# Projecting the next batch's q and k one to two steps earlier, stacking them with four loads each, and moving the second normalisation to VectorE

## The diff under test

The tasks of the next batch move: `hT0` from step 9 to the end of step 5, `hT1` from the end of step 9 to step 8, `q` from step 10 to 9, `k` from step 11 to 10. The parts of q are stored as low, high, low (three stores for two), so that each load takes two neighbouring parts: four loads of 256 KB in place of eight of 128 KB, for q and for k. The normalisation and modulation of the second layer norm leave ScalarE and GpSimd: VectorE does them in four operations of 128x256 at the end of step 10 (`modulate`) and four at the end of step 11 (`modulate_end`). VectorE reads the tasks `pr0` and `pr1` before its last bias of the step instead of behind it.

```diff
@@ -79,18 +79,21 @@
 
 STEPS = H
 AUX_PRO = ["hT0", "hT1", "q", "k"]
-AUX_MID = {0: "q1", 1: "k1", 2: "ytr2", 3: "v0", 5: "v1", 6: "ytr3", 7: "yT1", 9: "hT0", 10: "q", 11: "k",
+AUX_MID = {0: "q1", 1: "k1", 2: "ytr2", 3: "v0", 5: "v1", 6: "ytr3", 7: "yT1", 8: "hT1", 9: "q", 10: "k",
            12: "ytr0", 13: "h2T0", 14: "lg", 15: "pos"}
-AUX_END = {6: "yT0", 7: "pr0", 8: "pr1", 9: "hT1", 13: "h2T1", 14: "ytr1"}
+AUX_END = {5: "hT0", 6: "yT0", 7: "pr0", 8: "pr1", 13: "h2T1", 14: "ytr1"}
 POST = ["ytr2", "ytr3", "yT0", "yT1", "pr0", "pr1", "h2T0", "h2T1", "lg", "pos"]
 AHEAD = ["hT0", "hT1", "q", "k"]
 LONG = ["q", "k", "q1", "k1", "v0", "v1", "pr0", "pr1", "lg", "pos"]
-NORM_STEP = 11
+MODULATE_STEPS = [10, 11]
 LAG = 2
 
 PV_PARTS = [[0], [1], [2, 3]]
 PV_AT = {6: (0, 0, 0), 7: (0, 0, 1), 9: (0, 0, 2), 10: (0, 1, 0), 11: (0, 1, 1), 12: (0, 1, 2),
          14: (0, 2, 0), 15: (0, 2, 1), 0: (1, 2, 2), 2: (1, 3, 0), 3: (1, 3, 1), 4: (1, 3, 2)}
+
+
+QK_ROWS = [(1, 0, 1), (0, 1)]
 
 
 def step_tasks(kind, i, places=(AUX_MID, AUX_END)):
...
@@ -314,16 +315,17 @@
                 sp.wait_ge(aux_free, turn_of(kind, b, name) + 1)
                 d = qk_d[i][m]
                 n = nth_part(kind, b, name)
-                sp.dma_start(d[0], part_hi[i][:].bitcast(F32)).then_inc(stored[i], 16)
-                sp.dma_start(d[1], part_lo[i][:].bitcast(F32)).then_inc(stored[i], 16)
-                sp.wait_ge(stored[i], 32 * n)
+                for s, part in enumerate(QK_ROWS[i]):
+                    sp.dma_start(d[s].rearrange("d h t -> h d t"), (part_lo if part else part_hi)[i][:].bitcast(F32)
+                                 ).then_inc(stored[i], 16)
+                sp.wait_ge(stored[i], 16 * len(QK_ROWS[i]) * n)
                 for hh in range(2):
-                    for blk in range(4):
-                        part = blk % 2 if i == 0 else blk // 2
-                        rows = slice(64 * hh + D * blk, 64 * hh + D * (blk + 1))
-                        src = d[part].rearrange("(r a d) t -> a d r t", a=2, d=D)[hh]
-                        dst = (q_st[m][rows, hh:HH:2, :] if i == 0 else k_st[m][rows, :, :]).bitcast(F32)
-                        sp.dma_start(dst, src).then_inc(stacked[i], 16)
+                    for two in range(2):
+                        rows = slice(64 * hh + 2 * D * two, 64 * hh + 2 * D * (two + 1))
+                        first = 1 - two if i == 0 else 0
+                        src = d[first:first + 2].rearrange("s d (r a) t -> a (s d) r t", a=2)[hh]
+                        dst = q_st[m][rows, hh:HH:2, :] if i == 0 else k_st[m][rows, :, :]
+                        sp.dma_start(dst.bitcast(F32), src).then_inc(stacked[i], 16)
 
             def load_residual(p):
 
...
@@ -476,7 +478,7 @@
                 if hl == 0 and 0 in slots:
 
                     for i in range(2):
-                        pe.wait_ge(stacked[i], 128 * (2 * b + m + 1))
+                        pe.wait_ge(stacked[i], 64 * (2 * b + m + 1))
                 for j in TILE_ORDER:
                     slot, col = TILE_AT[j]
                     if slot not in slots:
...
@@ -627,7 +629,7 @@
                     i = 0 if name[0] == "q" else 1
                     if kind != "pro":
 
-                        act.wait_ge(stored[i], 32 * (nth_part(kind, b, name) - 1))
+                        act.wait_ge(stored[i], 16 * len(QK_ROWS[i]) * (nth_part(kind, b, name) - 1))
                     nc.scalar.activation(part_hi[i][:], aux[:, :], ACT.Identity, bias=k.bqk[:, 2 * i + m:2 * i + m + 1]
                                          ).then_inc(hi_done, 1)
                 elif name[0] == "v":
...
@@ -712,13 +714,6 @@
                     for name in reads_of(kind, i, 1):
                         if name not in LONG:
                             task(kind, b, name)
-                    if i == NORM_STEP and kind in ("loop", "last"):
-
-                        act.wait_ge(shift_step, 2 * b)
-                        for tt in range(TT):
-                            ins = nc.scalar.activation(rows[:, tt, 0:C], x1[:, tt, :], ACT.Identity, bias=shift[:, tt:tt + 1],
-                                                       scale=rstd[1][:, tt:tt + 1])
-                        ins.then_inc(normed[1], 1)
 
             each_batch(act, body)
 
...
@@ -898,7 +892,8 @@
 
             def modulate(n):
 
-                dve.wait_ge(rstd_done[1], n)
+                dve.wait_ge(mv_done[1], n)
+                dve.nop(nofuse=True)
 
                 for tt in range(TT):
                     ins = v.scalar_tensor_tensor(out=rows[:, tt, 0:C], in0=x1[:, tt, :], scalar=mv[1][:, tt, 0:1],
...
@@ -907,7 +902,9 @@
 
             def modulate_end(n):
 
+                dve.wait_ge(rstd_done[1], n)
                 dve.wait_ge(h2_scaled, n)
+                dve.nop(nofuse=True)
 
                 for tt in range(TT):
                     ins = v.scalar_tensor_tensor(out=rows[:, tt, 0:C], in0=rows[:, tt, 0:C], scalar=rstd[1][:, tt:tt + 1],
...
@@ -960,12 +957,18 @@
                             dve.wait_ge(rows_free, B)
                             modulate(B)
                             modulate_end(B)
+                    early = [name for name in step_tasks(kind, i - 1, [AUX_END]) if name in LONG]
+                    for name in early:
+                        task(kind, b, name)
                     if kind != "end":
                         add_bias(kind, b, i, (2,))
                     for name in reads_of(kind, i, 0):
-                        task(kind, b, name)
+                        if name not in early:
+                            task(kind, b, name)
                     for name in reads_of(kind, i, 1):
                         task(kind, b, name)
+                    if i in MODULATE_STEPS and kind not in ("first", "end"):
+                        (modulate if i == MODULATE_STEPS[0] else modulate_end)(b)
 
             each_batch(dve, body)
 
...
@@ -1036,14 +1039,6 @@
                     pool.wait_ge(x1_done, p + 1)
                     deviations(1, p + 1)
                     pool.wait_ge(rstd_done[1], p + 1)
-                    g.tensor_tensor(shift[:], mv[1][:, :, 0], rstd[1][:], ALU.mult).then_inc(shift_step, 1)
-                    pool.wait_ge(shift_step, 2 * p + 1)
-                    g.tensor_tensor(shift[:], k.zeros[:], shift[:], ALU.subtract).then_inc(shift_step, 1)
-
-                    pool.wait_ge(normed[1], p + 1)
-                    g.tensor_tensor(h2, h2, mod_row[:, 2:3, :].to_broadcast([P, TT, C]), ALU.mult).then_inc(h2_scaled, 1)
-                    pool.wait_ge(h2_scaled, p + 1)
-                    g.tensor_tensor(h2, h2, mod_row[:, 1:2, :].to_broadcast([P, TT, C]), ALU.add).then_inc(h2_done, 1)
 
                 g.tensor_copy(rows[:, :, C:C + 1], tokens[:, bass.ds(p, 1), :].rearrange("p b t -> p t b"))
                 pool.wait_ge(slot_done, p + 1)
...
@@ -1491,7 +1486,7 @@
             return inner.enter_context(nc.sbuf_tensor(name, shape, dt))
 
         line_d = dram("line_d", [H, LIN + 1])
-        qk_d = [[dram(f"qk_d{i}{m}", [2, P, T]) for m in range(2)] for i in range(2)]
+        qk_d = [[dram(f"qk_d{i}{m}", [len(QK_ROWS[i]), D, HH, T]) for m in range(2)] for i in range(2)]
         low_d = dram("low_d", [3, E * R, LOWCOLS])
         pad_d = dram("pad_d", [LEAST * FT, ROW])
         rows_d = dram("rows_d", [E * REGION, ROW])
```

More of the change, by code:

```diff
@@ L199, in attention @@
         var = [sb(f"var{i}", [P, TT]) for i in range(2)]
-        shift = sb("shift", [P, TT])
         rstd = [sb(f"rstd{i}", [P, TT]) for i in range(2)]
@@ L279, in attention @@
             [sem(f"{n}{i}") for i in range(2)] for n in ("stats_done", "mv_done", "var_done", "rstd_done", "normed"))
-        shift_step = sem("shift_step")
         mod_b_set, x1_done, h2_scaled, h2_done, rows_named, rows_free = (
@@ L843, in _ @@
             v.memset(k.carry[:], 0.0)
-            v.memset(k.zeros[:], 0.0)
             v.memset(k.bp_parts[:].bitcast(F32), 0.0).then_inc(bp_step, 1)
@@ L1513, in build @@
             k.xin = sb(inner, "xin", [P, TT, C])
-            k.zeros = sb(inner, "zeros", [P, TT])
             k.bp_parts = sb(inner, "bp_parts", [P, C], F32R)
```

## The computation

```python
h = _layernorm(x, axis=-1) * (1 + ca) + sa
...
    qkv = x @ W_attn + b_attn
    q, k, v = jnp.split(qkv, 3, axis=-1)
    q = q.reshape(B, T, H, D).transpose(0, 2, 1, 3)      # B 8, T 512, H 16, D 16
...
    att = jnp.einsum('bhtd,bhsd->bhts', q, k) * (1.0 / math.sqrt(D))
    att = att + rel_bias
    att = jnp.where(causal, att, -jnp.inf)
    att = jax.nn.softmax(att, axis=-1)
    y = jnp.einsum('bhts,bhsd->bhtd', att, v)
...
x = x + ga * _L0_attn_ref(h, ...)
h = _layernorm(x, axis=-1) * (1 + cb) + sb
x = x + gb * _L0_ffn_ref(h, ...)
```

## Where the time went without the edit

| | |
|---|---|
| median of 3 runs | 1074.81 us (1068.23 to 1077.52) |
| profiled execution, its own time | 1077.83 us, span 1076.0 us |
| TensorE matmul busy, share of the span | 917.2 us, 85% |
| VectorE busy | 649.2 us, 60% |
| ScalarE busy | 602.1 us, 56% |
| GpSimd busy | 411.8 us, 38% |
| last score of the attention part | 630.2 us |

### Profiler output for the unedited kernel

One profiled execution on the slowest core, in us unless ns is written; L12 is line 12 of the kernel. 1 busy time (PEld: TensorE's weight loads), 2 busy tenths in 40 slices (PEclk: granted clock), 3 DMA queues, 4 the chain that ended last, 5 costly groups with the idle time before them and its releaser, 6 DMA issues. The chain is left out here.

```text
span 1076.0 us, 22591 instructions
## 1 busy us (share of the span) xinstructions
PE 917.2 (85%) x6666; PEld 733.2 (68%) x6666; DVE 649.2 (60%) x2108; ACT 602.1 (56%) x1413; POOL 411.8 (38%) x409
## 2 busy tenths in 40 slices
PE   6687897997998997998989975148999999999996
PEld 3264575665665665765756654148999998999996
DVE  3785675765876776776767752244555555556553
ACT  2286676675775785775776750034445545545443
POOL 1043311512413333234123140405657656667545
PEclk9899898998999999998998995569999999999998
DMA  7788746746836846666466511476757747656443
GB/s 226 133 180 211 194 111 108 205 105 123 216 92 148 194 98 179 131 132 182 110 120 172 119 76 59 141 246 176 211 126 179 203 108 202 151 133 150 89 88 51
DMA packets 98049, 158.14 MB, mean 147 GB/s; under 512 B 12916, under 2 KB 58741, under 8 KB 97070
## 3 DMA queue, kind: packets, MB, share of 16 engines
q1 hardware_dynamic: 80862, 124.13, 46.6%
q0 software_dynamic: 17104, 33.10, 13.4%
HBM read 104.23 MB, written 65.76 MB: 158 GB/s over the span
## 5 line engine op out<-in xcount | busy, mean ns | idle before, releaser
L654 ACT ACTIVATE probs<-s_bank,neg_max 128x512 f32<-128x512 f32 (+3 forms) x512 | 254.9, 540 | 106.1 <-DVE neg_max L928 104.9
L928 DVE CUSTOM_DVE_ANT_0 s_bank<-s_bank,bias_w 128x512 f32<-128x512 f32 (+3 forms) x512 | 241.0, 511 | 43.3 <-PE s_bank L489 35.7
L510 PE MATMUL t_bank<-ident,probs 128*128 128x128 f32 x1280 | 213.3, 282 | 14.8 <-DVE probs_t L937 7.3
L489 PE MATMUL s_bank<-k_st,q_st 128*128 128x512 f32 (+3 forms) x512 | 175.2, 386 | 50.9 <-DMA k_st<-qk_d 25.3
L510 PEld LDWEIGHTS t_bank<-ident,probs 128*128 128x128 f32 x1280 | 148.2, 145 | 49.4 <-issue 15.8
L663 ACT COPY probs_t<-t_bank 128x512 f32<-128x512 f32 (+1 forms) x256 | 123.9, 484 | 66.5 <-PE t_bank L510 66.4
L1281 PE MATMUL h_bank<-x_hi,w_hi 128*128 128x256 f32 x560 | 158.4, 283 | 1.5 <-DVE x_lo L1399 1.5
L1281 PE MATMUL h_bank<-x_lo,w_hi 128*128 128x256 f32 x560 | 159.1, 284 | 0.0
L1345 ACT ACTIVATE silu<-h_bank,b 128x256 f32<-128x256 f32 x140 | 66.6, 476 | 165.2 <-PE h_bank L1281 165.2
L1281 PE MATMUL h_bank<-x_hi,w_lo 128*128 128x256 f32 x560 | 158.7, 283 | 0.0
L489 PEld LDWEIGHTS s_bank<-k_st,q_st 128*128 128x128 f32 x512 | 90.1, 196 | 97.0 <-ACT probs L654 55.0
(11 more groups left out here) (186 smaller groups left out, 1545.5 us busy)
## 6 DMA issues: line engine op xcount, KB each, us to landing
q_st<-qk_d SPq DMA_DIRECT2D x128, 128.0 KB, 4.7
k_st<-qk_d SPq DMA_DIRECT2D x128, 128.0 KB, 4.5
rows_d<-pad_d SPq DMA_DIRECT2D x24, 521.0 KB, 6.7
raw<-in_w_all SPq DMA_DIRECT2D x48, 256.0 KB, 3.4
tile_m<-rows_d SPq DMA_DIRECT2D x35, 265.0 KB, 4.0
tile_x<-rows_d SPq DMA_DIRECT2D x36, 256.0 KB, 3.4
qk_d<-part_hi SPq DMA_DIRECT2D x32, 256.0 KB, 3.9
qk_d<-part_lo SPq DMA_DIRECT2D x32, 256.0 KB, 4.7
```

Source lines behind the costliest of these rows:

```text
L489: mm = pe.matmul(s_bank[n % 4][:, col:col + w], q_st[m][:, hl, j * P:(j + 1) * P], k_st[m][:, hl // 2, 0:w], start=True, stop=True)
L510: mm = pe.transpose(t_bank[n % 2][:, col:col + P], probs[h % 4][:, src:src + P], k.ident[:])
L654: nc.scalar.activation(probs[i % 4][:, P_AT[j]:P_AT[j] + w], s_bank[(3 * i + slot) % 4][:, col:col + w], ACT.Exp, bias=neg_max[:, i % 4, j ...
L928: v.tensor_tensor_reduce(s, s, k.bias_w[:, i, T - w:T], -1.0, BIG, ALU.add, ALU.min, neg_max[:, i % 4, j:j + 1]).then_inc(biased, 1)
```

## Measured

Change in run time: +4.3%.

The changed kernel takes 1119.92 us (median of 4 runs, 1117.77 to 1126.97) against 1076.16 us before in the same comparison: ratio 1.0434, 95% interval 1.0393 to 1.0476, 44 us slower. The profiled execution took 1126.97 us.

The account below looks back on a forecast made before the run. TensorE was taken to set attention's pace. Savings of 16 to 20 us at boundaries, 4 at h2T0 and perhaps 2 before the first batch, against 7 to 10 lost to VectorE, gave about 14 off: 1061 us, 1047 to 1075 in 8 of 10.

Parts of the forecast that it names:

- The step that failed: At batch boundaries in attention: k stack about 8 us sooner against waits of 3 to 5 us, saving 16 to 20 us.
- three gains for the k stack: Before each batch: task one step earlier, about 4.5 us; q loads not holding SyncE's queue 3.60 us; k loads needing half of 3.60.
- The wait for k where a batch begins: TensorE's first score of a batch waits for the stacked q and k; most of this wait was to go.
- the 20 us counted: TensorE's waits at batch starts in attention: seven boundaries at about 3 us, some 20 us.
- VectorE's new work: Eight 128x256 operations a batch at steps 10 and 11, 3.4 us; TensorE waits for biased scores, 7 to 10 us in all.
- The way to the slower side that was named: VectorE's 3.4 us on the path in seven batches, 24 us; bandwidth limits loads, only 12 us of waits go; about 1086 us.

## Looking back

### Why the prediction was wrong

**The main cause is the way the change writes the q and k parts to DRAM.** To let one load take two parts, it ordered the DRAM copy by dimension and then head, while the rows in SBUF are by head and then dimension. The store became 8 groups of 16 rows and ran on half of the DMA engines: 0.45 of them busy and 146 GB/s during the store, against 0.84 and 326 GB/s once the columns of the weights were ordered to match. With that reordering alone (the kernel with repaired stores, below) it takes 1059.5 us in place of 1119.9. With the 8 groups alone put into the kernel before, that one takes 1151.9 us for 1078.5. Of the 50 us that attention gained in length, half is idle time of TensorE and half the same matmuls at a lower granted clock (24.6 us, 0.92 for 0.96); with the reordering the clock is 0.97 and both are gone.

**The step that failed: "That is about 8 us sooner against waits of 3 to 5 us, so most of the boundary wait goes, even with the third q store and unchanged load bytes."** The forecast had three gains for the k stack: its task a step earlier (4.5 us), SyncE's queue no longer held for 3.60 us by the q loads, and half of the 3.60 us in which k's own loads are issued. It let the stores keep their old duration and priced the third at nothing. They did not keep it: from the first q store to the first q load it is 7.2 us at the end of a batch, for 2.7, and 7 to 12 us for the second half, for 3. SyncE issues in order and waits for its stores, so every microsecond of that came before the loads. From the first q store to the last k load issued it is 20.9 us, for 16.8 before (medians of seven batches), so what the earlier step gave was nearly lost again; with the columns reordered it is 15.9. The gains at the loads were smaller than counted as well: four loads are issued in 2.5 us, not in half of 3.60, and the q loads still go out ahead of k's stores. The third store is dear with slow stores (1077.1 us when it is left out); with stores on all engines it is not (it is still there at 1059.5 us).

**What was not looked at: the second half's stack.** The q and k of the second half of the heads (q1, k1) are stacked by the same code, did not move to an earlier step, and had no wait in the profile, so the prediction left them out. Their time to spare was only about 3 us: the chain from the first q1 store to the last k1 load grew by 7.2 us, and TensorE then waited 3.9 us for it at head 8, the first of the second half, in a batch of the trace. VectorE copies one bank of probabilities per head, and the spacing of these copies shows where a batch grew. The one interval that holds this wait, summed over eight batches, went from 26.8 to 61.9 us, 35 of the 50 us; the waits themselves are 26.6 us, and behind them the matmuls ran slower (0.79 us for one of 0.48 us, at a granted clock of 0.50).

**What was right, and what it was worth.** The wait for k where a batch begins can be removed: with the stores repaired the profile names it only before the first batch (8.7 us), one turn still waits 4.5 us at the same score with no releaser named, and the stretch around the turn of the batch falls by 25 us over the run, from 78.3 to 52.9. The waits there were larger than the 20 us counted: in the trace before, TensorE stands 31.9 us at the seven turns, 9.3 of them in a wait with no releaser named. But attention as a whole fell only by 8.5 us: the stretches from the copy of head 6 to that of head 13, which hold q, k and the new VectorE work, grew by 13 us. And a part of the wait found another owner: VectorE stands still after the last router operation of a batch, where the loop turns. This is VectorE in the kernel with repaired stores, and TensorE, which waits for it; the score that VectorE reads at 258.49 had been issued at 250.25.

```profile
254.40 0.16 DVE L784 TENSOR_TENSOR gates<-gexp,gates 128x4 f32<-128x4 f32 x1
258.49 0.70 DVE L925 CUSTOM_DVE_ANT_0 s_bank<-s_bank,bias_w 128x512 f32<-128x512 f32 x1 [3.93 <-issue]
```

```profile
250.25 0.48 PE L491 MATMUL s_bank<-k_st,q_st 128*128 128x512 f32 x1
...
259.85 0.44 PE L512 MATMUL t_bank<-ident,probs 128*128 128x128 f32 x2 [3.10 <-DVE probs_t L934]
```

The repaired kernel's 1059.5 us is close to the forecast 1061, but not all by the forecast terms: of 19 us by the traces, 8.5 are attention and 2 what precedes it; 9 lie behind the last copy of the attention part, a length that differs by as much between other kernels of this study (430 to 439 us), and are not explained.

**VectorE's new work**, the second normalisation, was forecast to take 3.4 us a batch and to make TensorE wait 7 to 10 us in all. It takes 3.3 us a batch (20 us in six). With the stores repaired, the normalisation put back on ScalarE and GpSimd makes attention 8.9 us shorter in the traces and removes six waits of TensorE of 1.9 us. So this part of the mechanism was right, though TensorE waits there for VectorE's copy of the probabilities and not for biased scores. The changed kernel has the same six waits, but they were in the forecast and explain none of its miss. In the whole time the price is not settled: 1056.7 us against 1059.5, intervals overlapping, since the part behind attention was 5.5 us longer, which is not explained.

**The way to the slower side that was named** (VectorE on the path, loads limited by bandwidth, 1086 us) was not the one that came: the loads were issued in 2.5 us and each landed about 5 us after its issue, as before. The stores were slow.

### What to carry to other kernels

When a diff rewrites the access pattern of a transfer, price the transfer anew, both sides of it: write down the outermost dimension of each pattern, and keep it a multiple of 16, best one even run of rows, if need be by reordering the columns of a weight so that both sides have the same order. Count a wait of TensorE at more than its length where the granted clock falls behind it. When a piece of code is shared, ask of each of its uses how much time it has to spare, and not only of the one that shows a wait.

### What the runs showed of the hardware

A store of 256 KB that is described by 16, 8 or 4 outer groups kept 0.81, 0.43 and 0.23 of the DMA engines busy at 283, 142 and 76 GB/s. Even 16 groups cost something against 128 evenly spaced rows: an issue of 0.52 us for 0.34, 3.6 us from two q stores to their loads for 2.7, and 18 us in this kernel.

After TensorE had waited 3.9 us, its granted clock stood at 0.50 for the next 4 us, and a score of 128x512 took 0.79 us for 0.48. Over the attention part the clock was 0.92 with slow stores and 0.97 with repaired ones.

VectorE stood still for 3.9 us at the turn of the loop with nothing in the profile to wait for. Before the change gaps of 3.5 to 3.9 us lie at the same place, behind the wait for k. The Trainium skill's page "Runtime: NRT & Kernel Launch", section "Instruction fetch mechanics", says that a taken branch to a place outside the fetched instructions stalls until they are fetched; that would fit, but no run here tests it.
